# Two graph attention layers on one core: the first broadcast row of each layer loaded inside the prologue

### What is the reference?

```python
def _L0_gnn_ref(h, adj, W1, b1, W2, b2, W3, b3, a):
    ...
    s1 = jnp.einsum('nhc,hc->nh', W1h, a1)
    s2 = jnp.einsum('nhc,hc->nh', W2h, a2)
    e = jax.nn.leaky_relu(s1[:, None, :] + s2[None, :, :], ALPHA)
    e = jnp.where(adj[:, :, None] == 1, e, NEG)
    att = jax.nn.softmax(e, axis=1)
    h_prime = jnp.einsum('ijh,jhc->ihc', att, W3h)
    return h_prime.reshape(n, HEADS * C)

def _L1_gnn_ref(node_features, adjacency_matrix, W_w, W_b, a_w, a_b):
    ...   # the same form with 8 heads, then:
    h_out = h_out + node_features
    return jax.nn.elu(h_out)

h = jnp.maximum(_layernorm(x, axis=-1), 0.0)
x = x + _L0_gnn_ref(h, adj, ...)
h = jnp.maximum(_layernorm(x, axis=-1), 0.0)
x = x + _L1_gnn_ref(h, adj, ...)
return x
```

### Which lines change?

The first s1 row of layer 0 is now loaded by ScalarE's queue in the prologue, as soon as the score rows are stored, and that of layer 1 by SyncE's queue at the end of its prologue work. So that these loads overwrite nothing that the prologue uses, the first row buffer of layer 0 moves into unused space at the end of Xt, and that of layer 1 to the end of `work`, which grows by 192 words; the staging tiles `xf` of the prologue go from six to five. VectorE also waits for its own last addition in `norm_last`.

```diff
         WORK = 22656 + 512
-        work = sb("work", [P, WORK], f32)
+        XTRA = 192
+        work = sb("work", [P, WORK + XTRA], f32)
...
-        XS = 6
+        XS = 5
...
-        s1bc0 = [r.take(f32, H0, CH) for _ in range(2)]
+        spare0 = Region(NB * H0 * PARTS * K0, NB * XW // 2, Xt[:, :].bitcast(f32))
+        s1bc0 = [spare0.take(f32, H0, CH), r.take(f32, H0, CH)]
         stage0 = r.take(f32, IB, H0, 2 * PARTS * K0)
...
-        s1bc1 = [r.take(f32, CW) for _ in range(2)]
+        kept = Region(WORK + XTRA - CW, WORK + XTRA, work)
+        s1bc1 = [kept.take(f32, CW), r.take(f32, CW)]
...
             act.wait_ge(p.s["rows_stored"], 16 * IB)
+            if p.l == 0:
+                s1_load0(0, 0)
             exps(0)
...
             nc.vector.tensor_tensor(xm, xm, m[:, :, 0, 0:HD0], ALU.add).then_inc(x1_done, 1)
+            dve.wait_ge(x1_done, 1)
...
         def main0_act():
             act.sem_inc(bank_free0[0], 4)
-            s1_load0(0, 0)
             wait_alone(act, s1bc_in[0], 16)
...
         def early1_sync():
 
+            s1_load(0, 0)
             sync.wait_ge(pro[1].s["v_in_psum"], NB // 2)
...
-            s1_load(0, 0)
             span(0, True, False)
```

### What did one profiled run look like?

The page is one execution under the profiler, slowest core; times in us unless marked ns, Lnnn a source line. Parts: engine busy times, 40 slices in busy tenths (PEclk is TensorE's granted clock), DMA queues, the critical chain, the costliest instruction groups (busy, mean ns, idle before and its releaser), DMA issues.

```text
span 4195.2 us, 128665 instructions
## 1 busy us (share of the span) xinstructions
PE 3788.8 (90%) x53730; PEld 3354.2 (80%) x53730; DVE 3739.3 (89%) x3767; ACT 3599.8 (86%) x3361; POOL 840.6 (20%) x1042
## 2 busy tenths in 40 slices
PE   4599999999999996389999999999899999999994
PEld 2599999999999995268888778888778887788883
DVE  7876777777677767989999999999999999999998
ACT  4777787777777774599999999999999999999994
POOL 3155455555545554000000000000000000000000
PEclk8799999999999998699999999999999999999997
DMA  2778878878887883167777777777777777777776
GB/s 45 87 92 107 104 103 102 110 105 101 107 103 104 100 105 101 58 222 242 253 250 247 242 240 258 246 257 246 229 251 250 255 249 242 238 248 254 249 244 219
DMA packets 454807, 762.03 MB, mean 182 GB/s; under 512 B 18444, under 2 KB 170894, under 8 KB 441934
## 3 DMA queue, kind: packets, MB, share of 16 engines
q1 hardware_dynamic: 306764, 664.32, 47.8%
q0 software_dynamic: 139232, 78.40, 23.9%
q10 hardware_dynamic: 8226, 10.95, 1.1%
HBM read 871.76 MB, written 83.17 MB: 228 GB/s over the span
## 4 chain that ended last, share of the span: by engine, by line
PE 37%; ACT 17%; DVE 14%; issue 13%; POOL 11%; DMA 8%; SPq 1%; DVEq 0%; POOLq 0%; ACTq 0%
ACT work L975 16%; PE bank L1144 15%; PE bank L838 13%; PE bank L1137 7%; DMA work<-in_adj 6%; DVE work L1006 3%; DVE work L993 2%; POOL work L676 2%; POOL rec L908 1%; POOL w L899 1%; DVE work L444 1%; POOL work L897 1%; POOL work L898 1%; DVE Xt L463 1%; DVE work L459 1%
## 5 line engine op out<-in xcount | busy, mean ns | idle before, releaser
L975 ACT ACTIVATE work<-work,s_all 128x2048 int8<-128x2048 f32 x1216 | 2305.3, 2022 | 35.8 <-PE bank L1144 30.1
L1144 PEld LDWEIGHTS bank<-Xt,work 128*128 128x128 fp8e4 x32768 | 1532.4, 97 | 193.1 <-issue 125.6
L1144 PE MATMUL bank<-Xt,work 128*128 128x102 bf16 x32768 | 1570.4, 208 | 80.3 <-DVE work L1006 77.8
L838 PE MATMUL bank<-Xt,work 128*128 128x195 bf16 x16384 | 1434.1, 248 | 84.8 <-DVE work L780 70.1
L838 PEld LDWEIGHTS bank<-Xt,work 128*128 128x128 fp8e4 x16384 | 1412.2, 98 | 106.6 <-issue 104.6
L687 ACT ACTIVATE work<-work,s_all 128x512 int8<-128x512 f32 x1792 | 1121.9, 715 | 230.2 <-PE bank L838 224.0
L1006 DVE TENSOR_TENSOR work<-work 128x2048 int32<-128x2048 int32 x512 | 1187.6, 2319 | 9.2 <-ACT work L975 8.9
L993 DVE TENSOR_SCALAR work<-work,s_all 128x2048 fp8e4<-128x2048 f32 x832 | 1057.9, 1319 | 5.7 <-DMA work<-s_rows 4.9
L1137 PE MATMUL bank<-Xt,work 128*128 128x408 bf16 x4096 | 831.3, 344 | 50.2 <-PEq L1121 36.4
L1137 PEld LDWEIGHTS bank<-Xt,work 128*128 128x128 fp8e4 x4096 | 367.8, 96 | 317.1 <-issue 55.5
L766 DVE STREAM_TRANSPOSE work<-work 128x512 bf16<-128x512 bf16 x512 | 331.6, 685 | 282.5 <-DMA work<-in_adj 282.1
(11 more groups left out here) (109 smaller groups left out, 1326.7 us busy)
## 6 DMA issues: line engine op xcount, KB each, us to landing
work<-adjT SPq DMA_DIRECT2D x512, 1024.0 KB, 5.4
work<-in_adj POOLq DMA_DIRECT2D x256, 256.0 KB, 13.4
adjT<-work SPq DMA_DIRECT2D x64, 1024.0 KB, 5.3
work<-s_rows SPq DMA_DIRECT2D x32, 1024.0 KB, 8.3
work<-s_rows ACTq DMA_DIRECT2D x16, 512.0 KB, 4.8
work<-x_dram SPq DMA_DIRECT2D x16, 512.0 KB, 6.8
x_in<-in_x POOLq DMA_DIRECT2D x64, 64.0 KB, 21.5
h_dram<-work SPq DMA_DIRECT2D x8, 512.0 KB, 2.6
```

The source lines that it names most:

```text
L838: last = nc.tensor.matmul(bank[n][:, t * PARTS * K0:(t + 1) * PARTS * K0], m[k % SLOTS][:, h, j // PAIR, i * P:(i + 1) * P, j % PAIR], X0[ ...
L975: last = nc.scalar.activation(mask8[k % SLOTS][:, :, j // PAIR, :, j % PAIR].bitcast(i8), s1, ACT.Sign, bias=s2_all[:, k * GJ1 + j, h:h + 1])
L1144: last = nc.tensor.matmul(acc[:, n * M1:(n + 1) * M1], mask8[k % SLOTS][:, i % WIDE, j // PAIR, i // WIDE * P:(i // WIDE + 1) * P, j % PAI ...
```

### What were the times without the change?

| | |
|---|---|
| median of 3 runs | 4205.6 us (4203.91 to 4527.81) |
| profiled execution, time / span | 4196.85 us / 4195.2 us |
| TensorE matmul busy | 3788.8 us (90%) |
| VectorE busy | 3739.3 us (89%) |
| ScalarE busy | 3599.8 us (86%) |
| GpSimd busy | 840.6 us (20%) |

### What was expected?

It took TensorE to bound layer 0's loop and VectorE layer 1's. Earlier starts of 4.6 and 4.5 us, less 0.5 us added cost, gave 8.6 us off 4205.6, so 4197 us, 8 times in 10 between 4184 and 4208.

### Did it help?

Run time stayed within half a per cent, down by 0.3%.

The kernel after takes 4189.15 us in the median (4186.72 to 4193.8, 8 runs), against 4204.24 us before. The ratio is 0.997 with a 95% interval of 0.9961 to 0.9979, that is 12.6 us faster (8.8 to 16.4 us of 4204.24). That is far inside 2%, but clear of the noise. The medians by themselves are 15.1 us apart; this text goes by the ratio, which has an interval. One of the eight runs of before, at 4527.81 us, lies over 7% above the others and is not part of the ratio.

What follows compares the result with a forecast made beforehand.

Steps and rivals of the forecast that it cites:

- Layer 0's start: Start of layer 0's main loop: with the row already loaded, ScalarE begins its Signs sooner; counted as 4.6 us earlier.
- The step that ScalarE, not VectorE, sets this start: Layer 0's loop start: VectorE's six transposes end at 149.9, ScalarE's seven Signs for the first mask only about 150.5.
- Layer 1's start: Start of layer 1's main loop: VectorE's 4.89 us idle before its compares goes, less the barrier's few tenths: 4.5 us.
- The carry to the end: Both main loops: each is one engine's nearly unbroken work, so beginning earlier ends it earlier by about the same time.
- The cost of 0.5 us for what is added: Prologues and last normalisation: issuing loads and waiting on the last add cost 0.5 us; five staging buffers add no wait.
- The way to the slower side: Layer 1's compares and Signs: moved row buffer slows reads, 5% adding 117 us, about 4314 us; slower by over 2%: 0.02.

### Why was the prediction right?

The main cause: each layer's main loop began with a wait on the load of its first broadcast row, a load that was issued only behind the barrier. With the loads in the prologue, ScalarE's idle time before its first Signs of layer 0 fell from 5.71 to 1.09 us and VectorE's before its first compare of layer 1 from 4.89 to 0.39 us. Both loops are one engine's almost unbroken work and carry the earlier start to the end: the kernel is 12.6 us faster by its ratio (8.8 to 16.4).

Point by point:

- Layer 0's start was forecast 4.6 us earlier. In the traces, from VectorE's first transpose behind the barrier to TensorE's first mask matmul it was 12.32 us before (146.19 to 158.51) and 7.69 us after (146.06 to 153.75): 4.63 us. The step that ScalarE, not VectorE, sets this start held: VectorE waited 0.59 us for ScalarE's Signs even after the change. With this load alone early the kernel was 7.1 us faster (3.4 to 10.9).
- Layer 1's start was forecast 4.5 us earlier. In the traces, from the last normalisation of layer 0 to the first compare of layer 1 it was 158.03 us before and 153.43 us after (1628.20 to 1781.63): 4.60 us. With this load alone early the kernel was 6.7 us faster (2.9 to 10.5).
- The carry to the end, argued from TensorE's 97% of the first loop and VectorE's 99% of the second, held also for a larger change: with five extra loads ahead of each first load 49.3 us were added at the starts, and the kernel became 45.4 us slower (38.7 to 51.7); a loss of up to a fifth on the way is not excluded. Single traces cannot show the carry of 4.6 us: with only layer 0's load early, layer 1's loop began at 1791.35 us, against 1790.72 us before, as layer 0's loop was 4.8 us longer in that trace.
- The cost of 0.5 us for what is added was the step that missed, on the safe side: next to nothing of it shows. ScalarE issued the load within a 10.02 us wait for VectorE. Five staging tiles instead of six cost nothing: from the last normalisation of layer 0 to VectorE's last subtraction of layer 1's prologue (its end taken as the first compare's start less the idle time before it) it was 153.14 us before and 153.04 us after. With the moved buffers, the five tiles and the added wait, but late loads, the ratio was 0.9998 (0.9989 to 1.0007).
- The way to the slower side, that a row buffer at a new place slows the reads in layer 1, did not happen. The busy share cannot tell it, as VectorE is 99% busy in layer 1's loop before and after; the work can: VectorE's 3767 instructions kept it busy 3739.3 us before and 3739.4 us after, and ScalarE's Signs of layer 1 took 2305.3 and 2305.2 us.

The forecast was 8.6 us, thus 4197 us; measured were 12.6 us (8.8 to 16.4) and 4189.15 us, inside the stated range of 4184 to 4208 us. The two starts make 9.2 us in the traces, the forecast without its 0.5 us of added cost; that sum lies within the interval of the time, near its lower end, and the forecast just below it. Whether the 3.4 us up to the middle of the interval are real stays open; no run isolates anything that small. With one load alone early the gain, 7.1 or 6.7 us, also lies above the shift of 4.6 us, and also within its interval.

The spans of the two traces alone would have said 7.3 us. The 1.9 us less are within what the loops differ from trace to trace: layer 0's loop, from the first mask matmul to the last normalisation, took 1474.2 us before, 1474.5 us after, and between 1472.3 and 1479.0 us over six traces of this case; layer 1's, from the first compare to the start of VectorE's last operation, 2399.2 us before, 2401.0 us after, and 2399.2 to 2401.3 us over the six. The two traces with the buffers at their old places have the shortest loops of layer 0 (1472.3 and 1474.2 us, against 1474.5 to 1479.0 us); so few traces do not show whether the new places cost something there, and by the interval of the run with the moved buffers and late loads the whole kernel is at most 0.07%, 2.9 us, slower for them. Besides, the profiled execution of before, 4196.85 us, lay about 7 us below the median of that kernel's timed runs.

The rule of the Trainium skill that bears on the cause stands in its page "DMA: Bandwidth & Descriptors", section "Rules for kernel authors": issue a transfer early, compute, and wait on its semaphore late, so that its fixed setup cost overlaps. This trace agrees: each transfer cost 4.6 us at its loop's start when it was issued behind the barrier, and nothing that can be seen when it was issued 84 and 87 us ahead of that start.

### What carries over to other kernels?

Look behind each barrier for a load whose data was ready before it: if the engines' idle time at the start of a phase ends on that load, and the phase is one engine's unbroken work, the gain to expect is the load's issue to landing, once for each phase (4.6 us each here). It needs a destination that the earlier phase does not use; here 192 words more, unused space at the end of Xt and one staging tile less were enough. A gain of 0.3% is told from the scatter by the idle time at the start and by repeated runs, not by the spans of two traces.

### What did the runs show of the hardware?

The load of 512 KB for layer 0 and that of 1024 KB for layer 1, each a short row broadcast to 128 partitions, took the same time from issue to landing in the trace before, 4.6 us each. With six loads run one after the other at each start, each of 512 KB took 4.85 to 5.04 us and each of 1024 KB 4.44 to 4.78 us, so twice the bytes, on the other queue, took no longer. Moved into the prologues, the two first loads took 4.9 and 5.6 us. The page "DMA: Bandwidth & Descriptors" of the Trainium skill, section "Anatomy of one DMA — SWDGE (gpsimd) path", has a fit of 2.0 us and the bytes at 436 GB/s, for loads issued by GpSimd. An estimate by it would be 4.4 us for the larger load, near what was measured, and 3.2 us for the smaller, 1.4 us less than measured; here, on ScalarE's and SyncE's queues, the measurement decides.
